# A fused gated cross-attention and feed-forward block: the feed-forward up product of a batch as one burst of eight tiles

## The diff under test

The list of `F1` steps enters the plan as one item of eight steps rather than two items of four. In the groups of batches 1 and 2 the step `KB` (GpSimd sums the second half of the next context, and SyncE then loads another) goes ahead of the whole burst; before, it stood between the halves. Weaving places an item by the middle of its cost, so the burst now stands near the middle of the group's list, after `MX` and ahead of `MR`; the halves stood near one quarter and three quarters, the second one behind `MR`.

```diff
-            fill[n + 2] = [("STK", x, 1), f1[:NI // 2], ("KB", x, 0), f1[NI // 2:]]
+            fill[n + 2] = [("STK", x, 1), ("KB", x, 0), f1]
...
-            fill[n + 1] = [("YT", p, 0), f1[:NI // 2], f1[NI // 2:]]
+            fill[n + 1] = [("YT", p, 0), f1]
```

## The computation

```python
def reference(x, ctx, mask, g_xattn, g_ffn, ...):
    # attention, for each of 4 batches and 16 heads
    q, k, v = layernorm(x) @ Wq.T + bq, ctx @ Wk.T + bk, ctx @ Wv.T + bv
    s = where(causal | padded, neg_inf, q @ k.T * 16 ** -0.5)
    x = x + tanh(g_xattn) * (softmax(s) @ v @ Wo.T + bo)
    # feed-forward
    h = butterfly(layernorm(x) @ W_exp + b_exp, up_weights)       # 1024 wide
    h = butterfly(gelu(h + up_bias), down_weights)
    return x + tanh(g_ffn) * (h @ W_con + b_con + down_bias)
```

## Baseline

| what | value |
|---|---|
| median of three runs | 496.5 us (495.75 to 497.11) |
| the profiled execution's own time | 498.35 us |
| its span | 496.6 us |
| TensorE (PE) busy | 408.9 us, 82% |
| VectorE (DVE) busy | 286.3 us, 58% |
| ScalarE (ACT) busy | 209.8 us, 42% |
| GpSimd (POOL) busy | 167.3 us, 34% |
| mean granted TensorE clock | 0.866 |
| chain that ended last, by engine | PE 57%, DVE 18%, ACT 6%, DMA 6%, SP's queue 6% |

### Profiler output for the unedited kernel

One profiled execution on the slowest core, in us unless ns is written; L12 is line 12 of the kernel. 1 busy time (PEld: TensorE's weight loads), 2 busy tenths in 40 slices (PEclk: granted clock), 3 DMA queues, 4 the chain that ended last, 5 costly groups with the idle time before them and its releaser, 6 DMA issues.

```text
span 496.6 us, 6519 instructions
## 1 busy us (share of the span) xinstructions
PE 408.9 (82%) x2012; PEld 229.1 (46%) x2012; DVE 286.3 (58%) x988; ACT 209.8 (42%) x354; POOL 167.3 (34%) x293
## 2 busy tenths in 40 slices
PE   5388969798658586789899978889999699698997
PEld 2264432563115244443357645333676343257556
DVE  3448867658997688755355594943656933314101
ACT  3240252138726356345554243454533566442320
POOL 8602039858992012322321121423211511220200
PEclk9667768599557597989899997898999799999999
DMA  8615699704610138009200091090000000000001
GB/s 256 89 49 163 170 143 181 112 1 58 73 44 24 63 59 114 2 1 119 54 11 14 23 131 40 3 128 3 11 24 11 3 0 2 2 12 11 22 1 42
DMA packets 30431, 28.13 MB, mean 57 GB/s; under 512 B 6706, under 2 KB 29688, under 8 KB 30268
## 3 DMA queue, kind: packets, MB, share of 16 engines
q1 hardware_dynamic: 29084, 26.60, 29.7%
q0 software_dynamic: 768, 0.59, 0.8%
q10 hardware_dynamic: 544, 0.52, 0.3%
HBM read 12.62 MB, written 2.10 MB: 30 GB/s over the span
## 4 chain that ended last, share of the span: by engine, by line
PE 57%; DVE 18%; ACT 6%; DMA 6%; SPq 6%; issue 4%; POOL 2%; ACTq 0%; DVEq 0%; POOLq 0%
PE ps_misc L1266 12%; PE ps_misc L1276 11%; PE ps_oacc L1239 6%; PE ps_st L1219 6%; PE ps_misc L1060 5%; PE ps_sm L1195 5%; SPq L500 5%; DMA stack<-mparts 4%; PE ps_misc L1089 4%; PE ps_misc L1100 4%; DVE ps_sm L916 3%; ACT probs L758 2%; DVE rest L865 2%; DMA cols<-in_L_xattn_bq_dram 1%; ACT L758 1%
## 5 line engine op out<-in xcount | busy, mean ns | idle before, releaser
L916 DVE CUSTOM_DVE_ANT_0 ps_sm<-ps_sm,tri 128x384 f32<-128x384 f32 (+3 forms) x256 | 120.2, 514 | 64.1 <-PE ps_sm L1195 62.9
L632 POOL TENSOR_SCALAR_AFFINE_SELECT probs<-probs 128x256 f32<-128x256 f32 (+1 forms) x160 | 59.7, 378 | 248.3 <-ACT probs L758 245.0
L758 ACT ACTIVATE probs<-ps_st 128x512 f32<-128x512 f32 x160 | 90.0, 595 | 90.4 <-PE ps_st L1219 88.9
L1219 PE MATMUL ps_st<-stack 100*128 100x512 bf16 (+3 forms) x256 | 66.4, 335 | 26.8 <-DMA stack<-mparts 19.1
L1195 PE MATMUL ps_sm<-stack 97*128 97x384 bf16 (+3 forms) x256 | 69.4, 338 | 8.2 <-DVE rowmax L916 8.1
L1266 PE MATMUL ps_misc<-xnT,Wu 128*128 128x512 f32 x128 | 58.8, 604 | 4.0 <-ACT hT L775 3.4
L1276 PE MATMUL ps_misc<-Wd,hT 128*128 128x256 f32 x256 | 57.7, 381 | 0.8 <-ACT hT L775 0.8
L1239 PE MATMUL ps_oacc<-probs,Vs 128*32 128x256 f32 (+3 forms) x512 | 51.3, 501 | 1.8 <-POOL probs L632 1.6
L1276 PEld LDWEIGHTS ps_misc<-Wd,hT 128*128 128x128 f32 x256 | 48.0, 190 | 9.2 <-ACT hT L775 1.7
L1219 PEld LDWEIGHTS ps_st<-stack 100*128 100x128 bf16 x256 | 24.2, 105 | 52.0 <-DMA stack<-mparts 20.8
L1195 PEld LDWEIGHTS ps_sm<-stack 97*128 97x128 bf16 x256 | 23.8, 104 | 52.5 <-issue 24.4
(11 more groups left out here) (147 smaller groups left out, 575.1 us busy)
## 6 DMA issues: line engine op xcount, KB each, us to landing
stack<-kp SPq DMA_DIRECT2D x42, 128.0 KB
stack<-qp SPq DMA_DIRECT2D x42, 128.0 KB
ctxA<-in_ctx_dram SPq DMA_DIRECT2D x8, 512.0 KB, 4.7
X<-in_x_dram SPq DMA_DIRECT2D x4, 512.0 KB, 4.9
out_dram<-ob SPq DMA_DIRECT2D x16, 128.0 KB, 1.7
Wu<-in_L_ffn_W_exp_dram SPq DMA_DIRECT2D x1, 1024.0 KB, 8.8
Wd<-in_L_ffn_W_con_dram SPq DMA_DIRECT2D x1, 1024.0 KB, 10.1
stack<-kp SPq DMA_DIRECT2D x12, 64.0 KB, 2.6
```

The costliest lines, as they stand in the source:

```text
L632: pool.affine_select(out=v, in_=v, compare_op=ALU.is_ge, fill=0.0, base=0, pattern=[[0, nblk], [1, P]], channel_multiplier=-1).then_inc(ma ...
L758: act.activation(probs[:, T * (n % P_RING):T * (n % P_RING) + T], ST[n % ST_RING][:, :], ACT.Exp, scale=SCALE).then_inc(exp_done, 1)
L916: ins = dve.tensor_tensor_reduce(out=SM[n % SM_RING][:, at:at + w], in0=SM[n % SM_RING][:, at:at + w], in1=tri[:, T - w:T], scale=1.0, sca ...
L1219: ins = pe.matmul(ST[n % ST_RING][:, at:at + w], Ks[b % 2][0:KROWS + 4, h, P * kt:P * kt + P], Qs[b % 2][0:KROWS + 4, h, P * kt:T], start= ...
```

## Timing with the edit

The edit cost 1.1% of the run time.

The kernel became slower: 502.46 us median of 14 runs (497.8 to 507.59) against 496.12 us of the kernel before in 14 runs beside them (492.97 to 498.73). The ratio is 1.0112, with a 95% interval of 1.0080 to 1.0144, so 5.6 us at the middle. One of the 14 runs of the changed kernel, the slowest, is left out of the ratio as disturbed.

A forecast was written before the change was run, and what follows sets the result against it. The prediction took TensorE as the bound: 2.1 us of waits saved a batch, 2.1 to 2.5 us coming back, so near zero twice and about 1 us lost once. It summed to 496.5 plus 0.5, 497.0 us, range 493.0 to 499.5.

The forecast's parts named there:

- TensorE bounds the stage, and only waits on its path count: Around the two bursts TensorE idles only 3.3 us of 32; removed table loads save only the waits they cause it.
- The merge takes away 2.1 us of waits a batch: At the bursts, one pair of table loads fewer saves TensorE 0.48 us for gelu and 1.64 us for first exp.
- The maxima come too late for the next group, by 1.7 us a batch: Behind the burst, scores can start at 7.0 us, but TensorE has only 5.3 us of other work and small waits.
- The sum, 496.5 plus 0.5 us: Whole kernel: 497.0 us, nearly unchanged; a chance of 0.42 for a time within 0.3%.
- near zero twice and a loss of about 1 us once: Net effect by batch: near zero for batches 0 and 1, about 1 us lost in batch 2, with less waiting before.
- Nothing happens ahead of the burst: Ahead of the burst the forecast named no new wait and gave no size; it counted new waits only behind it.
- The strongest way to the other side, 492 us, if the scores don't wait for the maxima's DMA: Behind the burst, VectorE reaches MR sooner or the next group has slack; 492 us, chance 0.28 of over 0.3% faster.
- the 6 us: Total saving over three batches, 2.1 us of TensorE's waits in each, if no new waits took their place.

## Looking back

### Why the prediction was wrong

It forecast 497.0 us, no change that can be measured; the kernel took 502.46 us, 1.1% more (ratio 1.0112, 1.0080 to 1.0144). The main cause of the slowdown is a term that the prediction didn't have. Ahead of batch 0's burst GpSimd's sums run beside VectorE's normalization, which then takes 3.19 us in place of 1.46 us, and TensorE, whose first burst no longer covers this, waits 2.76 us for VectorE's maxima and then runs at the lower clock, so that the first eight matmuls of the burst take 5.01 us and not 3.60 us. With the sums put right behind the burst, and nothing else changed, the kernel took 1.0041 (1.0006 to 1.0076) of the time before: some 3.5 of 5.6 us are the sums' place (the difference of the ratios 1.0112 and 1.0041, times 496 us; by the two intervals, 1.2 to 5.9 us). That run moved the sums in batches 0 and 1 at once. The stretch of the trace around batch 0's burst became 2.9 us longer by the change and 2.8 us shorter again by the sums' move (45.1 and 45.6 us in the two kernels with the sums ahead of a burst of eight, 41.2 to 42.8 us in the six others); whether the rest of the 3.5 us comes from batch 1, where no normalization runs beside the sums, isn't shown.

- **TensorE bounds the stage, and only waits on its path count.** Half right. Six table loads and 6.7 us of ScalarE's busy time went away and bought nothing that shows in the time. But waits aren't all: TensorE's busy time on the same 2012 matmuls rose from 408.9 to 412.7 us, as its mean granted clock fell from 0.866 to 0.854, and the prediction had no term for the clock.
- **The merge takes away 2.1 us of waits a batch** (a gelu wait of 0.48 us and the 1.64 us for the first exp behind a burst). The first is gone. The second is not: each burst has its load back to exp, so one is left, and it starts later, for TensorE does other work before the first scores. A wait of 1.48 us stands behind the burst in each of the three batches. In batches 0 and 1 the merge gave 0.9 us, not 2.1; in batch 2, where the exps' waits rose from 1.1 to 1.8 us, nothing.
- **The maxima come too late for the next group, by 1.7 us a batch.** The length of that chain was right, 4.2 us before and after. The wait shows behind none of the three bursts, since TensorE isn't ready earlier: from the end of batch 0's burst to the next group's first scores it spent 6.6 us, 1.48 us of them the wait for exps, where the prediction allowed 5.3 us. With the first scores moved directly behind the burst the exps' wait fell to 0.42 us, and a wait of 1.36 us for the maxima's DMA stood in its place. The prediction added two delays that run side by side, where the later one alone counts.
- **The sum, 496.5 plus 0.5 us.** Its own terms, near zero twice and a loss of about 1 us once, make about 1 us. Neither comes near 5.6 us.
- **Nothing happens ahead of the burst.** This is the step that failed, and it stands in the prediction only as a gap: the sum looks at what lies behind the burst. The first burst of four was TensorE's cover for a VectorE that was behind. With the sums at their new place but two bursts of four the normalization took 3.20 us as well, TensorE waited no longer for maxima than before, and the ratio was 1.0013 (0.9973 to 1.0053). So the overlap needs the missing cover to hurt. And the later burst alone, with the sums behind it, leaves a wait of 1.03 us there.
- **The strongest way to the other side, 492 us, if the scores don't wait for the maxima's DMA.** They didn't, and still the 6 us weren't kept, for the reasons above.

The Trainium skill, "SBUF — State Buffer", section "Who interferes with whom", says that VectorE and GpSimd share a pair of SBUF ports, that some VectorE instructions, tensor_scalar among them, can need it, and that the one that starts first blocks the other for its whole instruction. The traces agree with it: the longest of the four normalizing instructions took 1.23 us, 0.40 us being the median before, beside sums of which the longest took 1.26 us. That it is the port, no run here shows.

The Trainium skill, "ScalarE: Activation LUTs", section "Table sets: the hidden batching unit", advises to batch activations by table set. The change does just this, and here it didn't pay: of the 42.7 us of batch 0's stretch TensorE had waited only 2.9 us for ScalarE, and the merge took away 0.9 us of them. Even with all eight tiles merged at the place of the first four, and no other step moved, the kernel took 1.0131 (1.0078 to 1.0185) of the time before; the second burst had covered the maxima's way to the next group, and behind batch 1's burst TensorE now waited 1.34 us for it, where it hadn't waited before.

What stays open is the last 0.4% with the sums behind the burst. TensorE's waits around the three bursts were then 11.4 us, 12.0 before, so waits don't explain it in that trace. Batches 0 and 1 alone gave 1.0020 (0.9982 to 1.0057) and batch 2 alone 1.0025 (0.9985 to 1.0065), both within noise. A lower clock behind the remaining waits is a guess, not shown.

### What to carry to other kernels

A block of work with next to no waits of its own, woven between dependent steps, is cover for the other engines; before two blocks are made one, list what each of them covers, ahead of it and behind it, and not only what the seam costs. A step that moves along with the block, here three sums of 2.8 us on the least busy engine, needs its own look at what it will run beside. Delays of two engines behind one block can run side by side, as exps and maxima did here: then take the longer, not the sum.

### What the hardware showed beyond that

Whether a wait lowers TensorE's clock differed between executions of the same order. Behind batch 0's burst, with the sums right behind it and the same wait of 1.48 us, the value product of 16 matmuls took 1.94 us in one trace and 1.07 us in another, in which only batch 2 was ordered differently. First the one, then the other, each as the timeline has it and then in the windows view, where the third figure from the end is the granted clock, 0.50 and 1.00:

```profile
248.52 1.09 PE L1219 MATMUL ps_st<-stack 100*128 100x256 bf16 x4 [1.48 <-ACT probs L758]
...
249.97 1.94 PE L1239 MATMUL ps_oacc<-probs,Vs 128*32 128x384 f32 x16
...
249.97:251.90 1.93, 1.93 (x18) 0.66 (x18) 0.87 (x4) 0.33 (x1) 0.52 (x2) 0.50 0.02 4
```

```profile
247.80 0.88 PE L1219 MATMUL ps_st<-stack 100*128 100x256 bf16 x4 [1.48 <-ACT probs L758]
...
248.83 1.07 PE L1239 MATMUL ps_oacc<-probs,Vs 128*32 128x384 f32 x16
...
248.83:249.90 1.07, 1.07 (x18) 0.49 (x18) 0.88 (x4) 0.54 (x2) 0.81 (x2) 1.00 0.03 6
```

In the kernel with all eight tiles at the place of the first four, a value product of 8 matmuls behind a wait of 1.65 us took 1.06 us in batch 0, and behind one of 1.66 us 1.94 us in batch 1. These are the two levels, 2.4 and 1.2 GHz. With the sums right behind the burst, the stretch around batch 1's burst took 39.56 us at a mean granted clock of 1.00; with the sums ahead of it, as changed, 42.09 us at 0.96, with only 0.5 us more waits.

Ahead of the first place that any of the eight kernels orders differently, where all eight have the same list of steps, their traces already differ: the value product ahead of batch 0's burst starts between 221.62 and 226.03 us. Around batch 0's burst itself the kernel before took 42.73 us, and the kernel with only batch 2 merged, which has the same order there, 41.15 us. So the length of such a stretch in one trace is good to 1 or 2 us here, and differences below that need many runs.
